# Two attention blocks in one kernel: free PSUM banks, reordered first slots and earlier constants

## The chip, the cores and the metric

One core of one Trainium2 chip. The metric is device microseconds of one execution, the median of several runs.

## The reference

For each of 16 batches, with C = 256 channels, 128 inner channels, N = 512 positions and D = 32 (weights omitted here):

```python
# first block
W  = theta(x)^T @ phi(ctx) / N
y  = (W @ g(ctx)^T)^T
x1 = batch_norm(w_w @ y + w_b) + x
# second block
q, k, v = Wq @ x1 + bq, Wk @ ctx + bk, Wv @ ctx + bv
out = v @ softmax(q^T k)^T + x1
```

## The kernel before, in words

The first block is reassociated: mt = g^T phi (128x128), t1 = mt times the scaled w_w, and wy = t1^T theta, so that W is never formed. Products that need more than one pass are done in halves: a value is rounded to a high part, the low part is what is left, and `split_product` (L856) adds up high x high, low x high and high x low. For C = 256 that is six matmul pairs of 128x512.

`pgv` is phi, g and v of one batch together, in four products (j = 0 to 3), each with a PSUM bank. ScalarE saves the high part of v (L440), then VectorE saves phi and g with their bias (L659) and the low part of v (L660) and so frees the bank. `theta` is one such product; its high part is saved by ScalarE (L467), its low part by VectorE (L688). `mt` and `t1` are short (L926, L934). `wy` is two products of three matmuls; VectorE adds the norm's shift `x1_bias` and x and stores `x1` (L700). `k` and `q` (L864) are saved in high and low parts (L424, L432, L669, L676), written to DRAM by SyncE's queue and read back as a stack of 96 rows (L266, L272). `scores` (L962) go to the four banks `s_ps`; VectorE takes each row's maximum (`shift`, L636), ScalarE the exponential and its sum (L445), and the shift makes a trip through DRAM as well (L286, L288). `transposed_scores` (L978) with the shift as a 97th row go to the same four banks; ScalarE takes the exponential (L455) and its high part (L459), VectorE the low part (L723). `attend` (L1017) adds 12 matmuls for each half of the channels in `pv_ps`; VectorE scales (L711), GpSimd adds x1 (`add_out`, L365).

The work is written as slots, one for each batch, and each engine runs its own list of a slot in the order written. Slot s has: for batch s pgv 2 and 3, theta, mt, t1, wy, k and q; for batch s+1 pgv 0 and 1; for batch s-1 the scores; for batch s-2 transposed scores and attend. Slots 0, 1, 14 and 15 are written out; slots 2 to 13 are a loop of three passes with four slots each (`run_slots`, L235). GpSimd does `add_out` of batch s-2, first half, then x_l of batch s+1 (L360), `add_out`, second half, then ctx_l of batch s+2 (L354). VectorE casts the high parts that these two subtract: x_h (L571) and ctx_h (L566). SyncE loads x of batch s+2 when x1 of batch s is stored, and the contexts of batches 0 to 3 at the start.

PSUM has eight banks: four `s_ps`, two `pv_ps` and two `ring_ps`. All of pgv, theta, mt, t1, wy, k and q go through the two rings:

```python
        BANKS = [["pgv2", "theta", "pgv0", "wy0", "pgv1"], ["pgv3", "mt", "t1", "wy1", "kq"]]
```

so that `project_pgv` and `project_theta` wait for the save of what lay in their ring. Ahead of slot 0 VectorE works out the norm's scale (`batch_norm_scale`, L588 to L593); the shift (`batch_norm_shift`, L596 to L599) and the scaling of w_w (`scale_ww`, L609) stand within VectorE's slot 0. TensorE's `prepare_weights` (L837, L842) transposes the scaled w_w.

## Time and profile before

| | us |
|---|---|
| median of three runs | 339.47 (339.27 to 340.15) |
| the profiled execution | 339.86 |
| its span, first to last instruction | 338.1 |
| TensorE busy in it | 315.6 (93%) |
| VectorE, ScalarE, GpSimd busy | 232.1, 172.6, 124.8 |

PE is TensorE's matmuls, PEld its weight loads, DVE VectorE, ACT ScalarE, POOL GpSimd, SP SyncE; SPq is SyncE's queue as it issues a transfer. "out<-in" are the tiles by the program's names, x2 the number of instructions drawn together. The time in brackets is the idle time ahead of an instruction and what ended it. A matmul's end is modelled, so that the distance from one start to the next tells more than its length.

### The profile page before, as it was taken

The page shows a single profiled execution, that of the slowest core. Times are in us where ns is not written, and L with a number is a line of the kernel's source. Part 1 is how long each engine was busy: PE and PEld are TensorE (multiplying, and loading weights), DVE is VectorE, ACT ScalarE, POOL GpSimd, SP SyncE. Part 2 cuts the span into 40 slices and gives each one's busy share as a digit, 9 for nine tenths or more (in the row PEclk, how much of TensorE's full clock was granted, in tenths as well). Part 3 has the DMA queues.
Part 4 walks back from the last instruction along what each step waited for, and adds up shares of the span by engine and source line. Part 5 has one row for each costly group of instructions (what it writes and reads, how often), then busy time and mean ns, then how long its engine had stood idle before and what let it go on. Part 6 is the DMA issues. An engine that isn't in the chain of part 4 may idle for free.

```text
span 338.1 us, 5545 instructions
## 1 busy us (share of the span) xinstructions
PE 315.6 (93%) x1811; PEld 242.0 (72%) x1811; DVE 232.1 (69%) x454; ACT 172.6 (51%) x405; POOL 124.8 (37%) x70
## 2 busy tenths in 40 slices
PE   6939879999999999999999999999999999998695
PEld 2727657777777777777778777777877777886384
DVE  6584665859676776859676776868676676857562
ACT  4612337465555547466455547456454647455730
POOL 2650220442709062451709063351808063321130
PEclk9998999999999999999999999999999999999879
DMA  7602225344454546264453545263453634062302
GB/s 262 235 0 78 64 81 152 103 106 153 119 180 71 167 122 171 94 123 141 120 175 71 163 118 177 91 137 130 111 179 72 166 117 118 23 139 91 94 31 95
DMA packets 33020, 40.92 MB, mean 121 GB/s; under 512 B 7551, under 2 KB 15999, under 8 KB 33006
## 3 DMA queue, kind: packets, MB, share of 16 engines
q1 hardware_dynamic: 32862, 40.74, 42.9%
q8 instruction: 7, 0.11, 0.2%
q14 instruction: 7, 0.06, 0.1%
q10 hardware_dynamic: 144, 0.01, 0.0%
HBM read 28.22 MB, written 12.51 MB: 120 GB/s over the span
## 4 chain that ended last, share of the span: by engine, by line
PE 77%; DVE 8%; DMA 7%; ACT 4%; SPq 2%; issue 2%
PE ring_ps L856 37%; PE pv_ps L1017 23%; PE ring_ps L864 4%; PE s_ps L978 4%; PE s_ps L962 4%; PE ring_ps L926 4%; DMA ctx_sb<-ctx_dram 2%; DVE phig L659 2%; DMA kq_st<-shift_dram 2%; ACT v_h L440 2%; DVE v_l L660 2%; DMA shift_dram<-shift 1%; DVE shift L636 1%; DMA kq_st<-kq_dram 1%; DVE x L700 1%
## 5 line engine op out<-in xcount | busy, mean ns | idle before, releaser
L365 POOL TENSOR_TENSOR out_sb<-scaled,x 128x512 f32<-128x512 f32 x30 | 48.2, 1606 | 171.4 <-DVE scaled L711 170.8
L440 ACT CAST v_h<-ring_ps 128x256 fp32r<-128x256 f32 x64 | 23.8, 372 | 83.7 <-PE ring_ps L856 83.7
L445 ACT ACTIVATE probs<-s_ps,shift 128x512 f32<-128x512 f32 x60 | 41.1, 689 | 43.0 <-DVE shift L636 43.0
L659 DVE TENSOR_TENSOR phig<-ring_ps,pack_a 128x256 f32<-128x256 f32 x64 | 27.0, 422 | 46.3 <-ACT v_h L440 46.3
L1017 PE MATMUL pv_ps<-pt_h,v_h 128*128 128x512 f32 x128 | 57.2, 447 | 1.3 <-ACT pt_h L459 1.3
L723 DVE TENSOR_TENSOR pt_l<-pt,pt_h 128x512 fp32r<-128x512 f32 x60 | 44.6, 745 | 11.1 <-ACT pt_h L459 11.1
L1017 PE MATMUL pv_ps<-pt_l,v_h 128*128 128x512 f32 x128 | 52.0, 406 | 0.0
L1017 PE MATMUL pv_ps<-pt_h,v_l 128*128 128x512 f32 x128 | 51.6, 403 | 0.0
L856 PE MATMUL ring_ps<-pgv_wh,ctx_h 128*128 128x512 f32 x128 | 42.5, 413 | 4.4 <-ACT pgv_wh L412 1.6
L360 POOL TENSOR_TENSOR x_l<-x_sb,x_h 128x1024 fp32r<-128x1024 f32 x16 | 38.8, 2424 | 19.9 <-DVE x_h L571 17.2
L856 PE MATMUL ring_ps<-pgv_wl,ctx_h 128*128 128x512 f32 x128 | 40.5, 398 | 0.2 <-DVE pgv_wl L626 0.2
L856 PE MATMUL ring_ps<-pgv_wh,ctx_l 128*128 128x512 f32 x128 | 40.3, 395 | 0.0
L354 POOL TENSOR_TENSOR ctx_l<-ctx_sb,ctx_h 128x1024 fp32r<-128x1024 f32 x15 | 36.1, 2406 | 8.4 <-DVE ctx_h L566 8.4
L459 ACT CAST pt_h<-pt 128x512 fp32r<-128x512 f32 x60 | 37.1, 619 | 1.3
L636 DVE TENSOR_REDUCE shift<-s_ps 128x1 fp32r<-128x512 f32 x60 | 37.2, 679 | 0.5 <-PE s_ps L962 0.5
L856 PEld LDWEIGHTS ring_ps<-pgv_wh,ctx_h 128*128 128x128 f32 x128 | 22.7, 190 | 16.2 <-issue 6.1
L455 ACT ACTIVATE pt<-s_ps 128x512 f32<-128x512 f32 x56 | 33.7, 602 | 1.1 <-PE s_ps L978 1.1
L1017 PEld LDWEIGHTS pv_ps<-pt_h,v_h 128*128 128x128 f32 x128 | 24.7, 193 | 8.8 <-issue 3.8
L711 DVE TENSOR_TENSOR scaled<-pv_ps,inv_all 128x512 f32<-128x512 f32 x30 | 20.5, 685 | 14.6 <-PE pv_ps L1017 14.6
L1017 PEld LDWEIGHTS pv_ps<-pt_l,v_h 128*128 128x128 f32 x128 | 24.6, 192 | 6.6 <-DVE pt_l L723 0.8
L856 PEld LDWEIGHTS ring_ps<-pgv_wl,ctx_h 128*128 128x128 f32 x128 | 24.0, 188 | 6.4 <-DVE pgv_wl L626 0.7
L856 PEld LDWEIGHTS ring_ps<-pgv_wh,ctx_l 128*128 128x128 f32 x128 | 24.1, 188 | 5.9
(101 smaller groups left out, 473.6 us busy)
## 6 DMA issues: line engine op xcount, KB each, us to landing
ctx_sb<-ctx_dram SPq DMA_DIRECT2D x16, 512.0 KB, 5.3
x_sb<-x_dram SPq DMA_DIRECT2D x16, 512.0 KB, 3.5
out_dram<-out_sb SPq DMA_DIRECT2D x32, 256.0 KB, 2.6
kq_st<-kq_dram SPq DMA_DIRECT2D x45, 128.0 KB, 3.2
kq_dram<-kq_parts SPq DMA_DIRECT2D x60, 64.0 KB, 2.1
inv_all<-inv_dram SPq DMA_DIRECT2D x15, 256.0 KB, 4.5
pgv_raw<-w_pgv_dram SPq DMA_DIRECT2D x1, 512.0 KB, 4.7
klast_all<-klast_dram SPq DMA_DIRECT2D x4, 128.0 KB, 2.7
```

The source lines that it names most:

```text
L354: nc.gpsimd.tensor_tensor(ctx_l[b.of2()][:], ctx_sb[b.of4()][:], ctx_h[b.of2()][:].bitcast(F32), ALU.subtract).then_inc(ctx_l_done, 1)
L360: nc.gpsimd.tensor_tensor(x_l[:], x_sb[a.of2()][:], x_h[:].bitcast(F32), ALU.subtract).then_inc(x_l_done, 1)
L365: nc.gpsimd.tensor_tensor(out_sb[b.of2()][:, c, :], scaled[:, c, :], x1[b.of4()][:, c, :], ALU.add).then_inc(out_saved, 1)
L440: nc.scalar.copy(v_h[a.of4()][:, j, :], bank(a, f"pgv{j}")[:, PG:]).then_inc(vh_saved, 1)
L445: nc.scalar.activation(probs[:, j, :], s_ps[j][:], ACT.Exp, bias=shift[:, j:j + 1].bitcast(F32), accum_out=rowsum[:, j:j + 1]).then_inc(ex ...
L455: nc.scalar.activation(pt[:, i, :], st_bank(b, i)[:], ACT.Exp).then_inc(expt_done, 1)
L459: nc.scalar.copy(pt_h[:, i, :], pt[:, i, :]).then_inc(pth_saved, 1)
L636: nc.vector.tensor_reduce(shift[:, j:j + 1], s_ps[j][:], AX_X, ALU.max, negate=True).then_inc(shift_done, 1)
L659: nc.vector.tensor_tensor(phig[:, j, :], src[:, 0:PG], bpg, ALU.add)
L723: nc.vector.tensor_tensor(pt_l[:, i, :], pt[:, i, :], pt_h[:, i, :].bitcast(F32), ALU.subtract).then_inc(ptl_saved, 1)
L856: last = nc.tensor.matmul(dst, stationary[i], moving[j], start=(n == 0 and m == 0), stop=(n == 2 and m == len(pairs) - 1))
L1017: last = nc.tensor.matmul(pv_ps[c][:], v[p][:, i, c * P:(c + 1) * P], pt_half[:, i, :], start=(step == 0), stop=(step == 3 * NT - 1))
```

## The change

Batches 0 to 2 take other banks (`first_banks`): those of the scores and of attend, while these are free. The waits for the rings' saves go with them, and some others come. The norm's shift and w_w's factor scale/N are worked out ahead of slot 0, and ScalarE multiplies w_w. The warm-up of the exponential's table on ScalarE stands behind the fourth save of v instead of the third. Slots 2 to 5 are written out and the loop has two passes. In slots 0 and 1 pgv 0 of the next batch stands ahead of t1, pgv 1 ahead of wy, and in slot 1 wy ahead of the scores. Slot 2 has an order of its own; slot 3 has theta ahead of the transposed scores. The diff, cut to its core (TensorE's and VectorE's slot 0 follow as rows instead). New lines 425 to 560 are ScalarE's, 610 to 840 VectorE's, those from 930 on TensorE's; within a slot's list a line with + and one with - of the same name is a move:

```diff
@@ -96,10 +96,19 @@
+        def first_banks(n):
+            return [dict(pgv0=ring_ps[0], pgv1=ring_ps[1], pgv2=s_ps[2], pgv3=s_ps[3], theta=pv_ps[0], mt=pv_ps[1],
+                         t1=pv_ps[1], wy0=s_ps[2], wy1=s_ps[3], kq=pv_ps[0]),
+                    dict(pgv1=ring_ps[1], theta=pv_ps[1]),
+                    dict(pgv1=pv_ps[0], pgv3=pv_ps[1], wy0=pv_ps[0], wy1=pv_ps[1])][n]
...
-            if is_static(batch, 0) and item == "pgv1":
-                return ring_ps[1]
-            return ring_ps[0 if item in BANKS[0] else 1]
+            usual = ring_ps[0 if item in BANKS[0] else 1]
+            for n in range(3):
+                if is_static(batch, n):
+                    return first_banks(n).get(item, usual)
+            return usual
@@ -230,9 +240,9 @@
-            slot(Batch(0, 0))
-            slot(Batch(0, 1))
-            with eng.Fori(1, B // 4) as quad:
+            for n in range(6):
+                slot(Batch(0, n))
+            with eng.Fori(2, B // 4) as quad:
@@ -415,6 +425,12 @@
+            def scale_ww():
+                act.wait_ge(ww_scale_done, 1)
+                for c in range(CK):
+                    nc.scalar.activation(ww_scaled[:, c, :], ww_raw[:, c, :], ACT.Copy,
+                                         scale=bn[:, 8, c:c + 1]).then_inc(ww_scaled_done, 1)
@@ -481,13 +497,14 @@
+                    scale_ww()
...
+                    save_v_high(s, 3)
...
-                    save_v_high(s, 3)
...
+                    save_v_high(s.plus(1), 0)
...
-                    save_v_high(s.plus(1), 0)
@@ -496,20 +513,48 @@
+                    save_v_high(s.plus(1), 0)
...
+                    save_v_high(s.plus(1), 1)
+                    exponential(b, 0)
+                    exponential(b, 1)
+                    save_k_high(s)
+                    save_q_high(s)
+                    exponential(b, 2)
+                    exponential(b, 3)
+                elif is_static(s, 2):
+                    save_v_high(s, 2)
+                    save_v_high(s, 3)
+                    save_theta_high(s)
+                    save_mt(s)
...
+                    save_t1_high(s)
+                    transposed_exponential(c, 0)
+                    save_pt_high(c, 0)
+                    transposed_exponential(c, 1)
+                    save_pt_high(c, 1)
+                    transposed_exponential(c, 2)
+                    save_v_high(s.plus(1), 1)
+                    save_pt_high(c, 2)
+                    transposed_exponential(c, 3)
+                    save_pt_high(c, 3)
+                    save_k_high(s)
+                    save_q_high(s)
...
-                    save_v_high(s.plus(1), 1)
-                    save_k_high(s)
-                    save_q_high(s)
...
-                    transposed_exponential(c, 0)
-                    save_pt_high(c, 0)
-                    transposed_exponential(c, 1)
-                    save_theta_high(s)
+                    if is_static(s, 3):
+                        save_theta_high(s)
+                        transposed_exponential(c, 0)
+                        save_pt_high(c, 0)
+                        transposed_exponential(c, 1)
+                    else:
+                        transposed_exponential(c, 0)
+                        save_pt_high(c, 0)
+                        transposed_exponential(c, 1)
+                        save_theta_high(s)
@@ -602,14 +647,6 @@
-            def scale_ww():
-                dve.wait_ge(pack_b_loaded, 16)
-                for c in range(CK):
-                    nc.vector.tensor_scalar(ww_scaled[:, c, :], ww_raw[:, c, :], scale[:, c:c + 1], 1.0 / N,
-                                            ALU.mult, ALU.mult).then_inc(ww_scaled_done, 1)
@@ -618,6 +655,8 @@
+            nc.vector.tensor_scalar(ww_scale, scale, 1.0 / N, None, ALU.mult).then_inc(ww_scale_done, 1)
+            batch_norm_shift()
@@ -755,21 +792,47 @@
+                    save_pgv(s.plus(1), 0)
...
-                    save_pgv(s.plus(1), 0)
-                    row_max(b, range(NT))
+                    split_high(s.plus(2))
+                    save_pgv(s.plus(1), 1)
...
-                    row_inverse(b)
-                    save_pgv(s.plus(1), 1)
+                    row_max(b, range(NT))
...
+                    row_inverse(b)
+                elif is_static(s, 2):
+                    save_pgv(s, 2)
+                    save_pgv(s, 3)
+                    save_theta_low(s)
+                    save_pgv(s.plus(1), 0)
+                    save_t1_low(s)
+                    for h in range(CK):
+                        save_x1(s, h)
+                    save_pt_low(c, 0)
+                    save_pt_low(c, 1)
+                    save_pgv(s.plus(1), 1)
+                    save_pt_low(c, 2)
+                    row_max(b, range(1))
+                    save_pt_low(c, 3)
+                    row_max(b, range(1, NT))
+                    save_k_low(s)
+                    save_q_low(s)
+                    split_x_high(s.plus(1))
+                    scale_out(c, 0)
+                    row_inverse(b)
+                    scale_out(c, 1)
...
-                    save_pt_low(c, 0)
-                    save_theta_low(s)
+                    if is_static(s, 3):
+                        save_theta_low(s)
+                        save_pt_low(c, 0)
+                    else:
+                        save_pt_low(c, 0)
+                        save_theta_low(s)
@@ -868,7 +931,8 @@
-                pe.wait_ge(x1_saved, count(a, CK, CK))
+                if not is_static(a, 0):
+                    pe.wait_ge(x1_saved, count(a, CK, CK))
@@ -888,17 +952,26 @@
-                    pe.wait_ge(thetal_saved, count(a.plus(-1), 1, 1))
-                elif j == 1 and not first:
+                    if is_static(a, 1) or is_static(a, 2):
+                        pe.wait_ge(pgv_saved, count(a.plus(-1), NT, NT))
+                    else:
+                        pe.wait_ge(thetal_saved, count(a.plus(-1), 1, 1))
+                elif j == 1 and is_static(a, 2):
+                    pe.wait_ge(kl_saved, 1)
+                    pe.wait_ge(ql_saved, 1)
+                elif j == 1 and is_static(a, 3):
+                    pe.wait_ge(pgv_saved, count(a, NT, 1))
+                elif j == 1 and not first and not is_static(a, 1):
                     pe.wait_ge(x1_saved, count(a.plus(-1), CK, 1))
-                elif j == 2:
-                    pe.wait_ge(pgv_saved, count(a, NT, 1 if first else 2))
-                elif j == 3 and first:
+                elif j == 2 and not first:
                     pe.wait_ge(pgv_saved, count(a, NT, 2))
-                elif j == 3:
+                elif j == 3 and not first and not is_static(a, 1) and not is_static(a, 2):
                     pe.wait_ge(kl_saved, count(a.plus(-1), 1, 1))
@@ -912,16 +985,21 @@
             def project_theta(a):
...
-                pe.wait_ge(pgv_saved, count(a, NT, 3))
                 if is_static(a, 0):
                     pe.wait_ge(wtheta_l_done, 1)
+                elif not is_static(a, 1):
+                    pe.wait_ge(pgv_saved, count(a, NT, 3))
                 split_product(bank(a, "theta")[:],
...
                                for kk in range(CK)]).then_inc(theta_ready, 1)
             def product_mt(a):
                 pe.wait_ge(pgv_saved, count(a, NT, NT))
+                if is_static(a, 2):
+                    pe.wait_ge(kl_saved, count(a.plus(-1), 1, 1))
+                    pe.wait_ge(ql_saved, count(a.plus(-1), 1, 1))
                 for j in range(NT):
@@ -937,7 +1015,7 @@
-                    if not is_static(a, LAST):
+                    if not (is_static(a, 0) or is_static(a, 2) or is_static(a, LAST)):
@@ -1039,19 +1117,41 @@
+                    project_pgv(s.plus(1), 0)
...
-                    project_pgv(s.plus(1), 0)
-                    scores(b)
+                    project_pgv(s.plus(1), 1)
...
+                    scores(b)
+                    project_k(s)
+                    project_q(s)
+                elif is_static(s, 2):
+                    project_pgv(s, 2)
+                    project_pgv(s, 3)
+                    project_theta(s)
+                    product_mt(s)
+                    project_pgv(s.plus(1), 0)
+                    product_t1(s)
+                    product_wy(s, 0)
+                    product_wy(s, 1)
+                    transposed_scores(c)
...
+                    for i in range(NT):
+                        for h in range(CK):
+                            attend(c, h, range(3 * i, 3 * i + 3))
+                        if i == 0:
+                            scores(b)
...
-                    transposed_scores(c)
-                    project_theta(s)
+                    if is_static(s, 3):
+                        project_theta(s)
+                        transposed_scores(c)
+                    else:
+                        transposed_scores(c)
+                        project_theta(s)
```

TensorE, slot 0, from theta on, before. t_h and t_l are t1's parts; the group with pgv_wh behind t1 is pgv 0 of batch 1.

```order
L856 MATMUL ring_ps<-x_h,wtheta_h 128x512 [waits wtheta_l_done,pgv_saved,x_l_done]
...
L837 MATMUL s_ps<-pack_a,ww_scaled 128x128 [waits ww_scaled_done,pack_a_loaded]
...
L926 MATMUL ring_ps<-phig 128x128 [waits pgv_saved]
...
L934 MATMUL ring_ps<-ww,mt 128x256 [waits ww_saved,mt_saved]
L856 MATMUL ring_ps<-pgv_wh,ctx_h 128x512 [waits thetal_saved,ctx_l_done]
...
L856 MATMUL ring_ps<-theta_h,t_h 128x512 [waits pgv_saved,t1h_saved,thetal_saved]
...
L856 MATMUL ring_ps<-theta_h,t_l 128x512 [waits t1l_saved]
...
L856 MATMUL ring_ps<-pgv_wh,ctx_h 128x512 [waits x1_saved]
```

The same place in the change:

```order
L919 MATMUL pv_ps<-x_h,wtheta_h 128x512 [waits wtheta_l_done,x_l_done]
...
L900 MATMUL s_ps<-pack_a,ww_scaled 128x128 [waits ww_scaled_done,pack_a_loaded]
...
L1004 MATMUL pv_ps<-phig 128x128 [waits pgv_saved]
...
L919 MATMUL ring_ps<-pgv_wh,ctx_h 128x512 [waits pgv_saved,ctx_l_done]
...
L1012 MATMUL pv_ps<-ww,mt 128x256 [waits ww_saved,mt_saved]
L919 MATMUL ring_ps<-pgv_wh,ctx_h 128x512 x2
...
L919 MATMUL s_ps<-theta_h,t_h 128x512 [waits t1h_saved,thetal_saved]
...
L919 MATMUL s_ps<-theta_h,t_l 128x512 [waits t1l_saved]
...
L927 MATMUL pv_ps<-x_0,pack_b 32x128 [waits pack_b_loaded,x1_saved]
```

pgv 0 and pgv 1 of batch 1 now stand ahead of wy, theta waits for no save, and pgv 0 waits for the saves of batch 0 instead of theta's.

VectorE, slot 0, from the third save of pgv on, before:

```order
L660 TENSOR_TENSOR v_l<-ring_ps,v_h 128x256
L609 TENSOR_SCALAR ww_scaled<-pack_b,bn 128x128 [waits pack_b_loaded]
...
L659 TENSOR_TENSOR phig<-ring_ps,pack_a 128x256 [waits vh_saved]
...
L571 CAST x_h<-x_sb 128x1024 [waits theta_ready,x_loaded1]
L566 CAST ctx_h<-ctx_sb 128x1024 [waits ctx_loaded2]
L630 COPY ww<-s_ps 128x256 [waits ww_ready]
L603 TENSOR_TENSOR q_bias<-vec,s_ps 128x1 [waits qv_ready]
L596 TENSOR_TENSOR bn<-vec 128x2
L597 TENSOR_TENSOR bn<-bn 128x2 [waits bn_steps]
L598 TENSOR_TENSOR bn<-bn,vec 128x2 [waits bn_steps]
L599 TENSOR_TENSOR x_bias<-bn,vec 128x2 [waits bn_steps]
L693 TENSOR_TENSOR t_l<-ring_ps,t_h 128x256 [waits t1h_saved,bn_steps]
L659 TENSOR_TENSOR phig<-ring_ps,pack_a 128x256 [waits vh_saved]
```

The same in the change, from the fourth save on:

```order
L699 TENSOR_TENSOR v_l<-s_ps,v_h 128x256
L669 COPY ww<-s_ps 128x256 [waits ww_ready]
L648 TENSOR_TENSOR q_bias<-vec,s_ps 128x1 [waits qv_ready]
L727 SCALAR_TENSOR_TENSOR theta_l<-pv_ps,vec,theta_h 128x512 [waits thetah_saved]
L616 CAST x_h<-x_sb 128x1024 [waits theta_ready,x_loaded1]
L698 TENSOR_TENSOR phig<-ring_ps,pack_a 128x256 [waits vh_saved]
...
L732 TENSOR_TENSOR t_l<-pv_ps,t_h 128x256 [waits t1h_saved]
L611 CAST ctx_h<-ctx_sb 128x1024 [waits ctx_loaded2]
L698 TENSOR_TENSOR phig<-ring_ps,pack_a 128x256 [waits vh_saved]
L699 TENSOR_TENSOR v_l<-ring_ps,v_h 128x256
L739 SCALAR_TENSOR_TENSOR x_0<-s_ps,x_bias,x_sb 128x512 [waits x_loaded0,wy_ready]
L739 SCALAR_TENSOR_TENSOR x_0<-s_ps,x_bias,x_sb 128x512 [waits wy_ready]
```

The scaling of w_w and the four steps of the norm (bn, x_bias) have left this stretch, and ctx_h of batch 2 stands behind t1's low part and ahead of the save of pgv 1 and of x1.

VectorE, the end of slot 2, in the loop, before:

```order
L636 TENSOR_REDUCE shift<-s_ps 128x1 [waits s_ready]
...
L711 TENSOR_TENSOR scaled<-pv_ps,inv_all 128x512 [waits inv_spread0]
L571 CAST x_h<-x_sb 128x1024 [waits theta_ready,x_loaded1]
L669 SCALAR_TENSOR_TENSOR kq_parts<-ring_ps,vec,kq_parts 128x128 [waits qh_saved]
L676 SCALAR_TENSOR_TENSOR kq_parts<-ring_ps,q_bias,kq_parts 128x128 [waits qh_saved]
...
L659 TENSOR_TENSOR phig<-ring_ps,pack_a 128x256 [waits vh_saved]
L660 TENSOR_TENSOR v_l<-ring_ps,v_h 128x256
L644 RECIPROCAL rowinv<-rowsum 128x4 [waits exp_done]
...
L711 TENSOR_TENSOR scaled<-pv_ps,inv_all 128x512 [waits pv_ready]
...
L566 CAST ctx_h<-ctx_sb 128x1024 [waits ctx_loaded0]
```

The same in the change, with the start of slot 3:

```order
L675 TENSOR_REDUCE shift<-s_ps 128x1 [waits s_ready] x3
L708 SCALAR_TENSOR_TENSOR kq_parts<-ring_ps,vec,kq_parts 128x128 [waits qh_saved]
...
L616 CAST x_h<-x_sb 128x1024 [waits theta_ready,x_loaded1]
L750 TENSOR_TENSOR scaled<-pv_ps,inv_all 128x512 [waits inv_spread0,pv_ready]
...
L750 TENSOR_TENSOR scaled<-pv_ps,inv_all 128x512 [waits pv_ready]
L611 CAST ctx_h<-ctx_sb 128x1024 [waits ctx_loaded0]
L698 TENSOR_TENSOR phig<-ring_ps,pack_a 128x256 [waits vh_saved]
L699 TENSOR_TENSOR v_l<-ring_ps,v_h 128x256
L698 TENSOR_TENSOR phig<-ring_ps,pack_a 128x256 [waits vh_saved]
```

In the loop x_h stands between the scaling of the first half and the low parts of k and q, and the second half's scaling and ctx_h come after the save of pgv 1. In the change x_h is ahead of both scalings, which stand close together, and the low parts of k and q and the save of pgv 1 are ahead of x_h.

## Rows read from the trace of the kernel before

**Rows 1.** Two stretches: busy time of each engine with instructions, granted clock, DMA share, GB/s:

```profile
24.00:26.00 2.00, 1.42 (x4) 1.18 (x5) 0.43 (x2) 0.00 (x0) 0.00 (x0) 0.59 0.00 0
70.00:90.00 20.00, 19.81 (x116) 15.55 (x115) 14.59 (x29) 11.37 (x28) 9.01 (x5) 1.00 0.45 126
```

**Rows 2.** The chain that ended last, pieces in order of time: start us, us, what:

```profile
44.31 3.29 DMA shift_dram<-shift
...
62.79 1.01 PE ring_ps L864 x32
...
66.81 2.81 PE ring_ps L856 x12
...
85.91 2.81 PE ring_ps L856 x12
...
276.98 2.81 PE ring_ps L856 x12
...
310.31 1.40 DMA shift_dram<-shift
```

**Rows 3.** TensorE's timeline: start us, us, engine, line, operation, [idle before <-releaser]:

```profile
9.04 0.64 PE L856 MATMUL ring_ps<-pgv_wh,ctx_h 128*128 128x512 f32 x2
...
15.49 0.38 PE L837 MATMUL s_ps<-pack_a,ww_scaled 128*128 128x128 f32 x2
...
16.04 1.16 PE L926 MATMUL ring_ps<-phig 128*128 128x128 f32 x8
...
18.85 0.67 PE L934 MATMUL ring_ps<-ww,mt 128*128 128x256 f32 x2 [1.65 <-DVE ww L630]
...
24.58 0.77 PE L856 MATMUL ring_ps<-theta_h,t_h 128*128 128x512 f32 x1 [3.66 <-DVE v_l L660]
...
27.27 0.87 PE L856 MATMUL ring_ps<-pgv_wh,ctx_h 128*128 128x512 f32 x2
...
30.33 0.74 PE L856 MATMUL ring_ps<-pgv_wh,ctx_h 128*128 128x512 f32 x2 [0.24 <-DVE v_l L660]
...
39.39 1.33 PE L962 MATMUL s_ps<-kq_st 96*128 96x512 f32 x4 [1.07 <-DMA kq_st<-kq_dram]
...
46.17 0.73 PE L856 MATMUL ring_ps<-pgv_wh,ctx_h 128*128 128x512 f32 x2 [0.24 <-DVE v_l L660]
...
71.79 1.05 PE L926 MATMUL ring_ps<-phig 128*128 128x128 f32 x8
...
72.60 0.48 PE L1017 MATMUL pv_ps<-pt_h,v_h 128*128 128x512 f32 x1
...
73.61 0.71 PE L856 MATMUL ring_ps<-pgv_wh,ctx_h 128*128 128x512 f32 x2
```

**Rows 4.** VectorE's timeline, 18 to 71 us:

```profile
18.68 1.94 DVE L596 TENSOR_TENSOR bn<-vec 128x2 f32<-128x2 f32 x1
...
20.65 2.27 DVE L597 TENSOR_TENSOR bn<-bn 128x2 f32<-128x2 f32 x1
...
22.95 0.16 DVE L598 TENSOR_TENSOR bn<-bn,vec 128x2 f32<-128x2 f32 x1
...
26.24 0.75 DVE L700 SCALAR_TENSOR_TENSOR x<-ring_ps,x_bias,x_sb 128x512 f32<-128x512 f32 x1 [1.81 <-PE ring_ps L856]
...
67.45 0.71 DVE L566 CAST ctx_h<-ctx_sb 128x1024 fp32r<-128x1024 f32 x1
```

**Rows 5.** GpSimd's timeline:

```profile
17.84 2.76 POOL L360 TENSOR_TENSOR x_l<-x_sb,x_h 128x1024 fp32r<-128x1024 f32 x1 [2.92 <-DVE x_h L571]
...
20.56 2.35 POOL L354 TENSOR_TENSOR ctx_l<-ctx_sb,ctx_h 128x1024 fp32r<-128x1024 f32 x1
...
65.21 2.40 POOL L360 TENSOR_TENSOR x_l<-x_sb,x_h 128x1024 fp32r<-128x1024 f32 x1
```

**Rows 6.** ScalarE's timeline, the save of v of batch 1:

```profile
32.03 0.37 ACT L440 CAST v_h<-ring_ps 128x256 fp32r<-128x256 f32 x1 [1.25 <-PE ring_ps L856]
```

**Rows 7.** SyncE's queue, k and q of batch 0 written to DRAM:

```profile
31.51 2.60 SPq L266 DMA_DIRECT2D kq_dram<-kq_parts  x4
```

23 lines of the change are left out of this document (11 added, 12 removed).

## The prediction

> **What bounds the kernel now.** I read the stretches first, then the chain, then TensorE's own timeline in the first two slots, then the engines it waits for there. From 70 to 90 us TensorE works 19.81 of 20 us at full clock, and the stretch from 24 to 26 shows a granted clock of 0.59, mostly the 1.2 GHz of its two levels, with 1.42 of 2 us busy [rows 1]. In the chain the slots are a clockwork: 66.81 to 85.91 is 19.10 us, and from 85.91 to 276.98 there are ten more of 19.11 [rows 2]. The first period lies in the loop's first pass through its code, most of the ten in later passes, so a fresh copy of a slot costs nothing in itself; and from slot 3 on nothing can be won by the edits. All that can move lies ahead of 66.8 us.
>
> TensorE's timeline shows how much that is [rows 3]. Six matmul pairs of one product (a "group") take 1.41 us, two groups 2.81; the k and q products of a batch take 1.01 [rows 2]. Slot 1 begins at 30.33 and slot 2 at 46.17. Between 9.04 and 30.33 stand seven groups, the prepared weights (15.49 to 16.04: 0.55), mt (71.79 to 72.60: 0.81), t1 (18.85 to the next start in the sequence, 0.3) and k and q: 7 x 1.41 + 0.55 + 0.81 + 0.3 + 1.01 = 12.5 us of work in 21.3 us. The rest is waiting: 1.65 us for wy's weights, 3.66 us ahead of the first wy product at 24.58, and, behind that idle time, 2.69 us for the two wy products (24.58 to 27.27) in place of 2 x 0.70 us at full clock: each product is three of the six matmuls of a group.
>
> Why TensorE stands still for 3.66 us is on VectorE [rows 4]. Two additions of 128x2 take 1.94 and 2.27 us. They end as GpSimd's two long subtractions end (17.84 + 2.76 = 20.60, 20.56 + 2.35 = 22.91) [rows 5]. Both operands of these additions are in SBUF. The cast at 67.45 begins under GpSimd's instruction that ends at 65.21 + 2.40 = 67.61, and ends 0.55 us after it, at 68.16. So I price VectorE's casts and its subtractions with two SBUF operands as held until GpSimd's instruction ends, plus 0.55 us of their own. The Trainium skill says the same of the pair ("SBUF — State Buffer", SBUF: two separate sides): whoever starts first has the shared port pair for the whole instruction. By it the change's earlier cast of the next context is delayed as below; without it the sum would be some 1.6 us shorter.
>
> **The change, part by part.**
>
> *Norm shift at once.* The four tiny steps and one new scaling step go ahead of ctx_l's first subtraction, at about 4.5 us. A step of 128x2 that finds GpSimd idle takes 0.16 (22.95) [rows 4]; with 0.04 from one to the next, five take 1.0 us and end near 5.5, where that subtraction starts now; it is held by GpSimd's half of the same work anyway. Cost 0, at most 0.1. Gain: the 1.94 + 2.27 us of VectorE at 18.68 are gone.
>
> *wy's weights on ScalarE.* Two copies of 128x128, each no longer than the 0.37 us of a 128x256 save [rows 6], fit behind the second save at 11.4, long before TensorE asks at 14.7. The two scalings leave VectorE. The table load of 1.28 us moves behind the fourth save; theta's save starts at 15.3 instead of 15.69, because theta itself is ready at 14.9. Cost 0: it is t1 and wy, four groups later, that need it.
>
> *Banks.* pgv2, pgv3 and theta of batch 0 no longer wait for a save; the groups run on from 9.04: theta at 13.3, weights 14.7, mt 15.2, pgv0 of batch 1 at 16.0, t1 17.5, pgv1 of batch 1 at 17.7, wy 19.1 to 20.5, k to 21.0. The new wait of pgv0 for all four saves of batch 0 is met at 14.7. Then q waits for x1. On VectorE the cast of context 2 is asked for at 19.1, after t1's save. GpSimd took up x_l of batch 1 at 17.4 (0.4 earlier than now [rows 5], as theta's save is) and holds the cast until 19.8; + 0.55, the save pair of pgv1 (0.75) and x1's two halves (1.40, each 0.75 with 0.1 of overlap [rows 4]) make 22.5. TensorE stands 1.4 to 1.5 us; slot 1 begins at **23.0**, 7.4 earlier than 30.33.
>
> *Slot 1.* pgv2, pgv3, theta without waits; mt at 27.2, pgv0 of batch 2, t1, pgv1 (in a bank of its own, behind k's and q's saves of batch 0 at 24.5, which are done), wy 31.1 to 32.5. Scores of batch 0 need k and q from DRAM: now 31.51 to 39.39 is 7.9 us [rows 3, 7]; q's low part is there at 24.5, so they can start at 32.4, just when wy ends. k waits for x1: the cast of context 3 is held by x_l of batch 2 until 31.9; + 0.55 + 0.75 + 1.40 = 34.6, a stall of 1.05. Slot 2 begins at **35.7** (now 46.17: 10.5 earlier).
>
> *Slot 2.* Its work is five groups, wy (1.41), mt, t1, k and q, the two score products (four matmuls of 0.235 each, 0.94) and 24 attend matmuls (5.64): 18.1 us. Three stalls by my walk. ScalarE is at two exponentials of batch 0 when pgv2 is ready, so theta's wait for the save costs 1.1. pgv0 of batch 3 follows mt and shares theta's bank: theta's two saves end 0.9 after mt. wy has no attend work ahead of it to cover t1's save: 0.95. With 0.05 at each restart 3.1, so attend ends at 35.7 + 18.1 + 3.1 = **56.9**; now the next slot's groups begin with the chain's piece at 66.81 [rows 2], 9.8 later. The shift's round trip (done at 37, back by 42 or 43) is covered by wy until 47.0.
>
> *Slot 3.* In the change GpSimd's order stays: add_out of batch 0, then x_l of batch 3. add_out waits for attend (pv) and starts at 57.3, 1.6 us; the cast of context 4, asked for at 57.9, gets in between (as the step that ended at 20.62 did between two GpSimd instructions [rows 4, 5]); x_l ends at 61.7. Theta, put first in this slot, is ready to run at 59.8: a stall of 2.05. Behind it transposed scores and mt; then the first pt_l subtraction is held by GpSimd's split of context 4 until 65.8, + 0.55, so pgv0 of batch 4 starts at 66.66. The same group starts at 73.61 now [rows 3]. Nothing behind it differs, so **6.95 us** stay. The waits that unrolling adds (attend for the scaled output, the scaled output for add_out) are met some 4 us early, since those instructions stand half a slot earlier.
>
> **Sum.** 339.86 for the profiled execution, which is 0.4 above the median of 339.47. 339.86 - 6.95 = 332.9, against the median **332.5 us**.
>
> **Rivals.**
> 1. *The DRAM trips are slower* (0.15). The load of x for batch 2 now starts 2.1 us before k's and q's writes (22.4 and 24.5), where it starts 3.2 before them now. The scores have no slack at 32.4. Bounds: nothing, or the 1.9 us by which a shift write right behind such a load is slower than one without it (3.29 at 44.31, right behind x of batch 3, against 1.40 at 310.31 [rows 2]). With the 1.05 of x1's stall as cover, 0.9 more: 333.4.
> 2. *The clock falls at the new stalls* (0.12). It fell once, behind 3.66 us of idle time, and not behind 1.65 [rows 1, 3]. The stall of 2.05 lies between. Price 2.69 - 1.40 = 1.3 and as much again if it comes twice: 333.8 to 335.1. The Trainium skill ("TensorE: Matmul & The Clock Gate", A second HAM failure mode) reports clocks that swing under short idle times as groups cycle through banks; the rows of this kernel's early slots show one fall only.
> 3. *Casts are not held* (0.12). The row at 67.45 is one case, and its hold was short. Then x1 comes 0.7 earlier in slot 0 and 0.9 in slot 1: 330.9.
> 4. *Slower: the stall of slot 3 recurs* (0.03). If GpSimd's late x_l were not caught up, every slot from 4 to 15 would pay; from 0.58 us a slot on (6.95 / 12) the kernel is slower, and at the full 2.05 it takes 332.5 + 24.6 = 357. Against it: in the usual order x_l ends at 67.61 and theta starts one group ahead of 71.79, 2.8 us later [rows 5, 3], because scaled is ready a quarter slot earlier.
> 5. *It doesn't do what it says* (0.04): slots 0 and 1 get faster, but slot 3 waits for a load or a trip that keeps its time. The contexts 0 to 3 are all asked for by 5 us, and x of batch 3 right after x1 of batch 1; I see no such wait. 338.5 to 339.5.
>
> **How the numbers follow.** Forecast 0.54, with errors of about 1.5 us either way in a walk of eight stalls. Leaving out the ends of rivals 2 and 3 and all of 4 and 5 gives 330.0 to 335.0. A measurement of this kernel can tell about 0.3% (1.0 us). Faster by more: 0.54 + 0.15 + 0.12 + 0.12 and a part of 5 = 0.95; within: 0.02; slower: 0.03.
>
> **What would show it.** TensorE's third pgv group of batch 1 at 23.0, of batch 2 at 35.7, of batch 3 at 56.9, and pgv0 of batch 4 at 66.7. VectorE: no step of 128x2 over 0.3 us; casts of contexts 2 and 3 longer than 1 us (not: rival 3). A stall of 2 us at theta of slot 3, ended by x_l. A granted clock of 1.00 from 12 to 66 us (not: rival 2). Scores of batch 0 released by the kq DMA later than 33 (rival 1). Periods of 19.1 from slot 4 on; longer ones, with GpSimd's x_l as releaser, would mean rival 4. The prediction is wrong if the fifth batch's pgv0 does not start between 64.2 and 69.2.

## The result, and the profile after the change

The changed kernel takes 330.00 us (median of four runs, 329.78 to 330.53), against 339.58 us for the kernel before in the same comparison (339.27 to 340.15): a ratio of 0.9718 with a 95% interval of 0.9700 to 0.9737. That is 9.6 us less. The forecast was 332.5, 7.0 less than the median of 339.47; the time lies on the lower edge of the range of 330.0 to 335.0. The profiled execution took 329.78 us with a span of 327.9 (before 339.86 and 338.1).

From the page of the changed kernel, busy times and the granted clock of the 40 slices:

```profile
PE 311.2 (95%) x1811; PEld 240.3 (73%) x1811; DVE 228.3 (70%) x453; ACT 172.8 (53%) x407; POOL 123.7 (38%) x70
...
PEclk9999999999999999999999999999999999999899
```

TensorE is busy 4.4 us less than before (315.6) though it has the same matmuls (in a second trace of each kernel it is 2.9 us, 313.2 against 316.1), and of the 40 slices of its clock one reads below nine tenths, at the end of the kernel.

TensorE's timeline of the changed kernel, slots 0 to 3, the lines that answer to [rows 3]:

```profile
14.49 0.38 PE L900 MATMUL s_ps<-pack_a,ww_scaled 128*128 128x128 f32 x2
...
20.71 0.64 PE L927 MATMUL pv_ps<-ctx_sb,pack_a 128*32 128x128 f32 x16
22.20 0.64 PE L927 MATMUL pv_ps<-x,pack_b 128*32 128x128 f32 x16 [0.85 <-DVE x L739]
22.78 0.73 PE L919 MATMUL ring_ps<-pgv_wh,ctx_h 128*128 128x512 f32 x2
...
34.38 0.65 PE L927 MATMUL ring_ps<-ctx_sb,pack_a 128*32 128x128 f32 x16 [0.64 <-DVE x L739]
...
35.39 0.73 PE L919 MATMUL ring_ps<-pgv_wh,ctx_h 128*128 128x512 f32 x2
...
39.45 0.70 PE L919 MATMUL ring_ps<-x_h,wtheta_h 128*128 128x512 f32 x2 [1.03 <-DVE v_l L699]
...
42.75 0.70 PE L919 MATMUL ring_ps<-pgv_wh,ctx_h 128*128 128x512 f32 x2 [0.77 <-DVE theta_l L727]
...
45.35 0.47 PE L919 MATMUL pv_ps<-theta_h,t_h 128*128 128x512 f32 x1 [0.55 <-ACT t_h L492]
...
61.51 0.73 PE L919 MATMUL ring_ps<-x_h,wtheta_h 128*128 128x512 f32 x2 [1.50 <-POOL x_l L370]
...
66.15 0.62 PE L919 MATMUL ring_ps<-pgv_wh,ctx_h 128*128 128x512 f32 x2
```

The prepared weights run at 14.49 with no wait, and pgv 0 of batch 1 follows at 15.95, ahead of wy. Slot 1 begins at 22.78 (before 30.33), slot 2 at 35.39 (46.17), slot 3 at 57.05 (66.65), and pgv 0 of batch 4 starts at 66.15 (73.61). The stall of 3.66 us is gone. Of what is left up to here the larger ones are six: q for x1 0.85, k for x1 0.64, then in slot 2 theta 1.03, pgv 0 of batch 3 0.77 and wy 0.55, and in slot 3 theta 1.50 for x_l.

VectorE in the same kernel, against [rows 4]:

```profile
5.24 0.16 DVE L644 TENSOR_TENSOR x_bias<-bn,vec 128x2 f32<-128x2 f32 x1
...
15.24 0.15 DVE L648 TENSOR_TENSOR q_bias<-vec,s_ps 128x1 f32<-128x1 f32 x1
...
19.02 1.14 DVE L611 CAST ctx_h<-ctx_sb 128x1024 fp32r<-128x1024 f32 x1
20.09 0.41 DVE L698 TENSOR_TENSOR phig<-ring_ps,pack_a 128x256 f32<-128x256 f32 x1
...
31.06 1.29 DVE L611 CAST ctx_h<-ctx_sb 128x1024 fp32r<-128x1024 f32 x1
...
57.85 1.37 DVE L611 CAST ctx_h<-ctx_sb 128x1024 fp32r<-128x1024 f32 x1
...
65.07 0.69 DVE L762 TENSOR_TENSOR pt_l<-pt,pt_h 128x512 fp32r<-128x512 f32 x1 [0.38 <-ACT pt_h L475]
```

The norm's last step ends at 5.40, ahead of the long subtraction; behind `q_bias` at 15.24 no step of 128x2 stands any more. The rows of 1.14, 1.29 and 1.37 us are casts of 128x1024, which take 0.68 us where nothing holds them.

GpSimd, against [rows 5]:

```profile
17.22 2.40 POOL L370 TENSOR_TENSOR x_l<-x_sb,x_h 128x1024 fp32r<-128x1024 f32 x1 [2.62 <-DVE x_h L616]
...
29.39 2.41 POOL L370 TENSOR_TENSOR x_l<-x_sb,x_h 128x1024 fp32r<-128x1024 f32 x1 [6.77 <-DVE x_h L616]
...
57.38 1.29 POOL L375 TENSOR_TENSOR out_sb<-scaled,x 128x512 f32<-128x512 f32 x1 [22.58 <-DVE scaled L750]
58.63 2.82 POOL L370 TENSOR_TENSOR x_l<-x_sb,x_h 128x1024 fp32r<-128x1024 f32 x1
...
75.17 1.62 POOL L375 TENSOR_TENSOR out_sb<-scaled,x 128x512 f32<-128x512 f32 x1 [10.12 <-DVE scaled L750]
```

Each of the three long casts ends 0.54 to 0.55 us after a GpSimd instruction: 17.22 + 2.40 = 19.62 and the cast 20.16, 31.80 and 32.35, 57.38 + 1.29 = 58.67 and 59.22. `add_out` took 1.29 us; x_l behind it took 2.82 in place of 2.41, with the cast getting in between. In slot 4 the order is the other way round: VectorE's cast of x starts at 74.95 and takes its 0.68 us, `add_out` starts under it at 75.17 and takes 1.62.

ScalarE, the scaling of w_w:

```profile
11.32 0.70 ACT L431 ACTIVATE ww_scaled<-pack_b,bn 128x128 f32<-128x128 f32 x2
```

The chain of waits, the two groups at the start of slots 4, 5, 7 and 14, against [rows 2]:

```profile
78.39 2.80 PE ring_ps L919 x12
...
97.50 2.80 PE ring_ps L919 x12
...
135.63 2.80 PE ring_ps L919 x12
...
268.95 2.80 PE ring_ps L919 x12
```

97.50 - 78.39 is 19.11, as before; 268.95 - 135.63 is 133.32, seven periods of 19.05. The periods were to be the same. Those of slots 4 and 5, which are written out, are (19.11 and 19.10); the loop's, from slot 6 on, take 19.03 to 19.08.

Last, two stretches at the end, where only one batch's attend is left. The changed kernel:

```profile
308.00:312.00 4.00, 3.00 (x7) 1.74 (x6) 1.46 (x3) 4.00 (x12) 0.00 (x0) 0.57 0.51 133
312.00:316.00 4.00, 3.87 (x13) 2.40 (x14) 3.33 (x9) 1.26 (x4) 0.00 (x0) 1.00 0.00 0
```

The same place in the kernel before, 8.7 us later:

```profile
316.00:320.00 4.00, 3.23 (x8) 1.55 (x7) 1.60 (x3) 4.00 (x10) 0.00 (x0) 0.74 0.59 131
320.00:324.00 4.00, 3.48 (x9) 2.38 (x9) 2.64 (x7) 1.95 (x6) 0.00 (x0) 0.50 0.00 0
```

Columns as in [rows 1]: the number before the DMA share is the granted clock. Both kernels fall to the lower level of 1.2 GHz there. The low stretch is longer in the trace of before.

Where the 10.2 us of span went, by the starts of the same matmul in the two traces:

| TensorE reaches | before | after | gain so far |
|---|---|---|---|
| third pgv group of batch 1 (slot 1) | 30.33 | 22.78 | 7.55 |
| of batch 2 (slot 2) | 46.17 | 35.39 | 10.78 |
| of batch 3 (slot 3) | 66.65 | 57.05 | 9.60 |
| pgv 0 of batch 4 | 73.61 | 66.15 | 7.46 |
| slot 4 | 85.75 | 78.23 | 7.52 |
| slot 14 | 276.81 | 268.79 | 8.02 |
| slot 15 | 296.39 | 288.31 | 8.08 |
| last transposed scores | 314.62 | 305.93 | 8.69 |
| last matmul | 334.03 | 324.31 | 9.72 |
| end of the span | 338.1 | 327.9 | 10.2 |

So 7.46 us come where 6.95 were forecast, and 2.7 from places where the forecast had nothing: 0.6 in slots 4 to 15, 0.6 between slot 15 and the last transposed scores (their wait for the shift's trip was 0.93 and is 0.37), 1.0 in the matmuls behind them, 0.5 behind the last matmul. All of these are differences of one pair of traces. The experiments ask first what these are, and then whether the steps ahead of them work as the prediction says.

### The profile page after: what moved, and what is told of

Its sections match the earlier page's. It is cut to its first block, busy times and chain, and to the rows that moved or that the text cites. A ratio compares the mean times of both kernels' runs of the same rounds, so it can differ in the third digit from the quotient of the medians.

```text
span 327.9 us, 5378 instructions
## 1 busy us (share of the span) xinstructions
PE 311.2 (95%) x1811; PEld 240.3 (73%) x1811; DVE 228.3 (70%) x453; ACT 172.8 (53%) x407; POOL 123.7 (38%) x70
## 4 chain that ended last, share of the span: by engine, by line
PE 78%; DVE 10%; ACT 6%; issue 2%; DMA 2%; POOL 1%; DVEq 0%; POOLq 0%
PE ring_ps L919 37%; PE pv_ps L1095 23%; PE ring_ps L927 4%; PE s_ps L1056 4%; PE ring_ps L1004 4%; PE s_ps L1040 3%; DVE phig L698 2%; DVE v_l L699 2%; ACT v_h L456 2%; DVE shift L675 2%; PE pv_ps L919 1%; DVE x L739 1%; ACT pt L471 1%; POOL x_l L370 1%; ACT probs L461 1%
## 5 line engine op out<-in xcount | busy, mean ns | idle before, releaser
L375 POOL TENSOR_TENSOR out_sb<-scaled,x 128x512 f32<-128x512 f32 x30 | 47.2, 1574 | 178.1 <-DVE scaled L750 177.0
L456 ACT CAST v_h<-ring_ps 128x256 fp32r<-128x256 f32 x60 | 22.4, 373 | 71.6 <-PE ring_ps L919 71.6
L698 DVE TENSOR_TENSOR phig<-ring_ps,pack_a 128x256 f32<-128x256 f32 x60 | 25.3, 422 | 41.6 <-ACT v_h L456 41.4
L1095 PE MATMUL pv_ps<-pt_l,v_h 128*128 128x512 f32 x128 | 51.3, 401 | 0.0
L919 PE MATMUL ring_ps<-pgv_wh,ctx_h 128*128 128x512 f32 x120 | 39.2, 408 | 2.8 <-ACT pgv_wh L422 1.3
L919 PE MATMUL ring_ps<-pgv_wl,ctx_h 128*128 128x512 f32 x120 | 37.6, 395 | 0.1
L919 PE MATMUL ring_ps<-pgv_wh,ctx_l 128*128 128x512 f32 x120 | 37.7, 395 | 0.0
L919 PEld LDWEIGHTS ring_ps<-pgv_wh,ctx_h 128*128 128x128 f32 x120 | 21.3, 189 | 12.1 <-issue 6.5
L1095 PEld LDWEIGHTS pv_ps<-pt_h,v_l 128*128 128x128 f32 x128 | 24.5, 191 | 4.1
L919 PEld LDWEIGHTS ring_ps<-pgv_wl,ctx_h 128*128 128x128 f32 x120 | 22.5, 188 | 5.7 <-DVE pgv_wl L665 0.5
```

The costliest lines, as they stand in the source:

```text
L375: nc.gpsimd.tensor_tensor(out_sb[b.of2()][:, c, :], scaled[:, c, :], x1[b.of4()][:, c, :], ALU.add).then_inc(out_saved, 1)
L456: nc.scalar.copy(v_h[a.of4()][:, j, :], bank(a, f"pgv{j}")[:, PG:]).then_inc(vh_saved, 1)
L698: nc.vector.tensor_tensor(phig[:, j, :], src[:, 0:PG], bpg, ALU.add)
L919: last = nc.tensor.matmul(dst, stationary[i], moving[j], start=(n == 0 and m == 0), stop=(n == 2 and m == len(pairs) - 1))
L1095: last = nc.tensor.matmul(pv_ps[c][:], v[p][:, i, c * P:(c + 1) * P], pt_half[:, i, :], start=(step == 0), stop=(step == 3 * NT - 1))
```

## Experiments

Times are medians; "before" and "after" are the two given kernels, and every ratio is to the kernel before on the same chip. In all jobs together the kernel before ran between 337.8 and 341.0 us, a wider band than its first three runs showed, so the positions of TensorE in the traces are the finer measure where an effect is under 1 us. They need a common zero: pgv 1 of batch 0 starts at 8.95 in the first trace of the changed kernel and at 9.10 in its second, and in the versions below anywhere up to 9.43, though it stands ahead of all that their edits touch in slots 0 to 2. Where this matters, the distance from there is given as well.

### Does the end belong to the change? The same two kernels once more

> The kernel before once more, for a second trace of its end. Open is what the changed kernel gained behind its slot 15: 1.6 us between the last start of slot 15 and the last matmul, of which 1.0 us goes with a low granted clock that lasted 6.5 us here and 3 us there. Theory 1 (chance): the low clock begins and ends elsewhere from execution to execution; this trace shows a different length, and the distance from the transposed scores at 314.6 to the last matmul differs by over 0.3 us from 19.4. Theory 2 (set by the program): 19.4 within 0.1, clock 0.50 from 320 to 324 again.

340.09 us (one execution). From the last transposed scores to the last matmul: 19.47 us, in the first trace 19.41. Alone this looks as if the long tail belonged to the kernel before.

> The changed kernel once more. Both theories: ratio 0.972 to the kernel before. Theory 1 (the end is chance): from the transposed scores of batch 14 to the last matmul not 18.4 us as in the first trace, but off by over 0.3. Theory 2: 18.4 within 0.1. pgv 0 of batch 4 starts at 66.2 within 0.3 either way.

331.13 us (330.32 to 331.14), ratio 0.9743 [0.9702, 0.9783]. Everything up to the last transposed scores stands within 0.2 us of the first trace (22.91, 35.52, 57.20, 66.32, 78.40, 306.08). Behind it the same instructions take 19.61 us in place of 18.38. The stretches:

```profile
308.00:312.00 4.00, 2.99 (x7) 1.28 (x6) 1.56 (x3) 4.00 (x11) 0.00 (x0) 0.73 0.62 135
312.00:316.00 4.00, 3.72 (x9) 2.80 (x10) 3.18 (x8) 1.41 (x4) 0.00 (x0) 0.50 0.00 0
```

At 312 to 316 the clock is 0.50 where the first trace of the same program had 1.00. The tail's length is chance, then: over all 14 traces of this study it lies between 18.38 and 19.88 us. About 1.0 us of the first pair's 10.2 is luck of the two profiled executions; with the second pair the span's difference is 338.3 - 329.3 = 9.0, and the medians' differences are 9.6 in the first comparison and 8.8 in this one (339.94 - 331.13).

The two other pieces at the end agree in both traces of a kernel, and yet no order or wait of the change accounts for them. From the last matmul to the end of the span it is 4.07 us in both traces of before and 3.59 and 3.61 in after; unroll_only and shift_early_only, with one edit each far from there and before's own last slots, show 3.57 and 3.59 already. The last wait for the shift's trip (0.93 and 0.91 before, 0.37 and 0.43 after) lies between 0.37 and 1.22 us over the versions of the changed kernel below. What sets either stays open.

### What shortens slots 4 to 15?

The changed kernel's `bn` has nine rows in place of eight, so every tile placed behind it in SBUF lies elsewhere. The kernel before with this alone (nothing uses the ninth row):

```diff
-        bn = sb("bn", [P, 8, CK])
+        bn = sb("bn", [P, 9, CK])
```

> The kernel before with the tile bn one row longer and nothing else: all tiles behind it in SBUF lie elsewhere, as in the changed kernel. Open is why two groups behind each other start 1.39 to 1.40 us apart in every slot of the changed kernel's traces and 1.41 in those of before, and why its loop's periods are 19.03 and not 19.11 (0.6 to 0.8 us in all). Theory 1 (where the operands lie): 1.39 to 1.40 and 19.03 here too; 0.8 us less over the kernel. Theory 2 (something else, such as what runs beside): 1.41 and 19.11, the time as before.

338.70 us (337.39 to 339.68, 12 runs) against 339.56 (17 runs), ratio 0.9972 [0.9955, 0.9988]. The chain of waits, slots 4 and 14:

```profile
85.78 2.80 PE ring_ps L856 x12
...
276.12 2.80 PE ring_ps L856 x12
```

(276.12 - 85.78) / 10 = 19.03 us a slot, 19.11 before [rows 2]. Twelve slots by 0.07 to 0.08 make 0.9 us, what the median shows. No instruction, order or wait differs. So the place of the tiles in SBUF moves TensorE's pace by 0.4%, and the changed kernel has this shift too: between slots 4 and 14 it gains 0.50 us (0.69 in the second pair of traces). Which tile's place matters, and whether another shift does the same, wasn't tried.

### The parts, one by one

**The norm's shift alone, in the kernel before:**

```diff
             batch_norm_scale()
+            batch_norm_shift()
...
-                    batch_norm_shift()
```

> The kernel before with its norm's shift worked out ahead of slot 0 and nothing else. Theory (VectorE's 128x2 additions are held by GpSimd's instructions and with them t1's low part, the save of pgv 0 and wy): the low part of t1 ends at 20.4 instead of 23.8, the first wy product starts at 22.2 instead of 24.58, at full clock (1.4 us for both, not 2.7), and slot 1 starts 3.3 us earlier; 3.3 us less in all (336.3 against 339.6). Rival (the trips through DRAM take the gain back in slots 1 and 2): under 1.5 us.

335.27 us (334.50 to 337.04), ratio 0.9886 [0.9851, 0.9921]: by the ratio 3.9 us less, where 3.3 were expected. Slot 1 starts at 26.77, 3.56 earlier, and slot 3 at 62.52, 4.1 earlier; the idle time ahead of wy is 1.34 us in place of 3.66, and from 16 to 30 us the granted clock is 1.00, so that wy runs at full pace. From the start of wy to slot 1 it is 4.70 us here and 5.75 before, so 1.05 of the 3.56 comes with the clock. This one line brings, alone, some 40% of the whole gain.

**The shift back at its old place, in the changed kernel:**

```diff
             nc.vector.tensor_scalar(ww_scale, scale, 1.0 / N, None, ALU.mult).then_inc(ww_scale_done, 1)
-            batch_norm_shift()
...
                     save_pgv(s.plus(1), 0)
+                    batch_norm_shift()
                     save_t1_low(s)
```

> The changed kernel with the four steps of the norm's shift in slot 0 again, behind the save of pgv 0 of batch 1. Theory (held by GpSimd): the first step starts at 18.7 and ends with GpSimd's x_l at 19.6, the others are free; t1's low part is 1.6 us late, wy's third product stalls by about 1.1 us, and x1 comes about 1.4 us later: 1.0 to 1.5 us more in all. Rival (no hold, four steps of 0.2): wy not late, x1 by 0.0 to 0.3: under 0.3 us more.

331.84 us (331.53 to 332.10), ratio 0.9780 [0.9736, 0.9824]; slot 1 starts at 23.93, 1.15 later, and slot 15 is 1.3 later. Of the 1.15 us, 0.19 stand at pgv 0 of batch 1 already (16.14 against 15.95), ahead of the four steps. VectorE:

```profile
18.87 0.80 DVE L641 TENSOR_TENSOR bn<-vec 128x2 f32<-128x2 f32 x1
...
20.09 0.16 DVE L644 TENSOR_TENSOR x_bias<-bn,vec 128x2 f32<-128x2 f32 x1
20.29 0.42 DVE L730 TENSOR_TENSOR t_l<-pv_ps,t_h 128x256 fp32r<-128x256 f32 x1
20.63 0.68 DVE L611 CAST ctx_h<-ctx_sb 128x1024 fp32r<-128x1024 f32 x1
```

Only the first of the four tiny steps is held (0.80 us, until 0.02 after GpSimd's end at 19.65), the others take 0.16. They delay t1's low part from 18.69 to 20.29, and TensorE stands 0.73 us for it within wy. Some of it is given back, since the cast behind now runs free in 0.68 us in place of 1.14. So the early shift is worth 3.6 us in the kernel before, where its steps met two GpSimd instructions and the clock fell, and 1.0 with the other edits made. Gains of parts don't add up.

**The slots written out, in the kernel before:**

```diff
-            slot(Batch(0, 0))
-            slot(Batch(0, 1))
-            with eng.Fori(1, B // 4) as quad:
+            for n in range(6):
+                slot(Batch(0, n))
+            with eng.Fori(2, B // 4) as quad:
```

> The kernel before with slots 2 to 5 written out and a loop of two passes, in the old order. Theory: nothing, within 0.3 us, periods of 19.10 in slots 3 to 5 as in the loop. Rival 1: the slots written out lack the loop's register instructions and are shorter, up to 0.2 us each: 0.5 to 0.8 us less. Rival 2: more code to load costs 0.5 us or more.

339.55 us (337.89 to 342.35, 10 runs), ratio 1.0015 [0.9987, 1.0044]: nothing that the time shows. In the trace slots 3 to 6 take 19.15 or 19.16 us each, where 19.10 were expected, and the later ones 19.11 to 19.15; with slots 4 and 5 of the changed kernel (19.11 and 19.10, against 19.03 to 19.08 in its loop) this hints at a small price of slots written out, some 0.05 us each, but slot 6 stands in the loop here, and the cause is open. The trace shows by chance something else, on TensorE:

```profile
18.57 0.67 PE L934 MATMUL ring_ps<-ww,mt 128*128 128x256 f32 x2 [1.65 <-DVE ww L630]
18.89 1.19 PE L856 MATMUL ring_ps<-pgv_wh,ctx_h 128*128 128x512 f32 x2
...
24.30 0.47 PE L856 MATMUL ring_ps<-theta_h,t_h 128*128 128x512 f32 x1 [2.51 <-DVE v_l L660]
```

In four traces of programs with this same slot 0 (before, before again, before_bn9 and this one), the clock fell once near here. In three it fell behind the long idle time, and wy ran at half pace. Here it fell behind the stall of 1.65, during pgv 0 (granted clock 1.00 from 18 to 19 us, 0.57 from 19 to 20, 0.50 from 20 to 22); by 24.30 it was up again, and the group behind wy starts 1.78 us after wy, not 2.69. Slot 1 starts at 29.00, 1.33 us earlier than in before. In shift_early_only, with the same stall of 1.65, it fell nowhere. The prediction's reading "behind 3.66 us, not behind 1.65" was drawn from one trace and doesn't hold.

**Batch 0's pgv 2 and 3 in the rings again, in the changed kernel:**

```diff
-            return [dict(pgv0=ring_ps[0], pgv1=ring_ps[1], pgv2=s_ps[2], pgv3=s_ps[3], theta=pv_ps[0], mt=pv_ps[1],
+            return [dict(pgv0=ring_ps[0], pgv1=ring_ps[1], theta=pv_ps[0], mt=pv_ps[1],
...
+                elif j == 2 and first:
+                    pe.wait_ge(pgv_saved, count(a, NT, 1))
+                elif j == 3 and first:
+                    pe.wait_ge(pgv_saved, count(a, NT, 2))
```

> The changed kernel with pgv 2 and pgv 3 of batch 0 back in the two rings and behind the saves of pgv 0 and pgv 1. Theory (theta of batch 0 sets theta's save, x_l of batch 1 and the cast behind it, and so x1): theta starts 0.8 us later (13.9 for 13.1) and all behind it moves by 0.8: 330.8 against 330.0. Rival (hidden by the stall of q for x1): under 0.2 us more.

331.93 us (331.16 to 332.61), ratio 0.9777 [0.9732, 0.9823]. Slot 1 starts 1.09 us later, slot 3 1.08 later. But pgv 1 of batch 0, ahead of the edit, starts at 9.43 and not at 8.95, 0.48 of it. The two free banks are worth the remaining 0.6 us, for 0.8 expected, with nothing given back.

**The casts of contexts 2 and 3 behind x1 and the row maxima, in the changed kernel** (slot 0; in slot 1 likewise, behind `row_max`):

```diff
                     save_t1_low(s)
-                    split_high(s.plus(2))
                     save_pgv(s.plus(1), 1)
                     for h in range(CK):
                         save_x1(s, h)
+                    split_high(s.plus(2))
```

> The changed kernel with the casts of contexts 2 and 3 on VectorE behind x1 (slot 0) and behind the row maxima (slot 1). Theory (the casts are held by GpSimd's x_l, and x1 behind them): x1 of batch 0 ends 1.1 us earlier, q's stall of 0.85 is gone; x1 of batch 1 earlier as well, k's stall of 0.64 gone; slot 2 starts 1.4 us earlier and so does everything behind it: 1.4 us less in all (328.6). Rival (the trips of k, q and the shift through DRAM become the bound): 0.3 to 0.9 us less, with scores waiting for kq_st.

330.88 us (330.54 to 331.09), ratio 0.9752 [0.9708, 0.9796]. Slot 1 starts at 22.78 as in after, slot 2 at 35.02, 0.37 earlier. TensorE came to this place later, though, for no reason of the edit: pgv 1 of batch 1 starts at 17.90, in after at 17.66. Counted from there slot 1 comes 0.24 us earlier and slot 2 0.6, where 1.4 were expected. VectorE in slot 0:

```profile
20.08 0.42 DVE L698 TENSOR_TENSOR phig<-ring_ps,pack_a 128x256 f32<-128x256 f32 x1 [0.73 <-ACT v_h L456]
...
20.75 1.40 DVE L739 SCALAR_TENSOR_TENSOR x<-s_ps,x_bias,x_sb 128x512 f32<-128x512 f32 x2
22.07 0.68 DVE L611 CAST ctx_h<-ctx_sb 128x1024 fp32r<-128x1024 f32 x1
```

The cast is no longer held (0.68 us at 22.07), but x1 starts at 20.75 as it did behind the held one. With the cast gone, VectorE stands 0.73 us for ScalarE's high part of v, the save of pgv 1, and starts it at 20.08, in after at 20.09. In slot 1 the same wait is 0.73 long and ends at 31.88 instead of 32.27. So the hold is real and its price in the chain was small: 0.24 and 0.37 us.

**Transposed scores ahead of theta in slot 2, in the changed kernel** (TensorE's order alone):

```diff
                     project_pgv(s, 3)
+                    transposed_scores(c)
                     project_theta(s)
...
-                    transposed_scores(c)
                     project_pgv(s.plus(1), 1)
```

> The changed kernel, in slot 2 TensorE's transposed scores of batch 0 ahead of theta, as in the loop; ScalarE's and VectorE's lists stay. Theory (the shift's trip through DRAM is not back): the transposed scores wait until 40.9 (the stack of the shift is issued at 38.2 and takes 2.5), theta starts at 41.9 instead of 39.45, and 0.9 of this is given back where the transposed scores stood: 1.5 us more at slot 3's start. Rival (slot 3 waits for GpSimd's x_l behind attend anyway): x_l moves with attend, so nothing is given back; if something else held x_l, the end would be the same as in the changed kernel.

333.36 us (332.10 to 333.68), ratio 0.9815 [0.9767, 0.9862]. Slot 3 starts 3.14 us later, twice what was expected. TensorE:

```profile
41.00 1.91 PE L1056 MATMUL s_ps<-kq_st 97*128 97x512 f32 x4 [2.56 <-DMA kq_st<-shift_dram]
42.70 1.05 PE L919 MATMUL ring_ps<-x_h,wtheta_h 128*128 128x512 f32 x2
...
44.97 1.05 PE L1004 MATMUL ring_ps<-phig 128*128 128x128 f32 x8
```

The shift's trip ends a stall of 2.56 us, which is the expected part, and behind it the clock is at its lower level: the granted clock from 41 to 44 us is 0.54. Four transposed scores and theta take 3.97 us (41.00 to 44.97), 2.43 at full pace (61.51 to 63.94 in after's slot 3). The extra 1.5 us is the clock. Having wy cover the shift's trip is thus the edit of slot 2 that pays.

**GpSimd's x_l of batch 3 ahead of `add_out` of batch 0, in the changed kernel** (slot 2):

```diff
             def slot(s):
+                if is_static(s, 2):
+                    split_x(s.plus(1))
                 if at_least(s, 2):
                     add_out(s.plus(-2), 0)
-                if at_most(s, B - 2):
+                if at_most(s, B - 2) and not is_static(s, 2):
                     split_x(s.plus(1))
```

> The changed kernel, in slot 2 GpSimd's x_l of batch 3 ahead of add_out of batch 0. Theory (add_out, which waits for attend, holds x_l and theta of batch 3): x_l runs from 56.6 to 59.0, theta starts at 59.9 and not at 61.5, without idle time. Behind it the first pt_l of slot 3 is asked for at 63.4 and is held by ctx_l of batch 4 until 64.5, + 0.55: pgv 0 of batch 4 starts at 65.3 for 66.15, 0.85 less in all. Rival (VectorE's hold does not apply there): the whole 1.6 us.

330.92 us (329.83 to 331.48), ratio 0.9731 [0.9702, 0.9761]. TensorE in slot 3:

```profile
60.50 0.70 PE L921 MATMUL ring_ps<-x_h,wtheta_h 128*128 128x512 f32 x2 [0.42 <-DVE v_l L701]
...
65.36 0.62 PE L921 MATMUL ring_ps<-pgv_wh,ctx_h 128*128 128x512 f32 x2
...
70.96 1.32 PE L1042 MATMUL s_ps<-kq_st 96*128 96x512 f32 x4 [0.40 <-DMA kq_st<-kq_dram]
```

Theta's stall is 0.42 us and no longer x_l's, and pgv 0 of batch 4 starts 0.8 us earlier, as expected. The subtraction that it waits for is held here: it is 0.94 us long from 64.03 and ends 0.55 after GpSimd's ctx_l (62.04 + 2.38 = 64.42). By slot 4 the gain is gone (78.22 against 78.23): the scores now wait for k and q from DRAM, and the next attend starts at 72.12 as in after. SyncE's queue of the same kernel:

```profile
60.86 0.34 SPq L312 DMA_DIRECT2D out_dram<-out_sb  x1
61.30 2.52 SPq L276 DMA_DIRECT2D kq_dram<-kq_parts  x4
...
65.30 3.51 SPq L282 DMA_DIRECT2D kq_st<-kq_dram  x3
```

The store of the output stands ahead of k's and q's write in the queue and waits for `add_out`. It is issued at 60.86 instead of 58.70, and the write behind it at 61.30 instead of 59.14. This alone doesn't cost the gain: in the last experiment below the store stands as late against TensorE's pgv 0 (4.50 us ahead of it in both), and the scores don't wait. What differs is that the three loads back took 3.51 us to issue here, 1.78 in after and 1.58 there; why is open.

**ScalarE's exponentials 2 and 3 of batch 0 behind the saves of pgv 2 and 3, in the changed kernel** (`row_inverse` moves along on VectorE):

```diff
                     save_q_high(s)
-                    exponential(b, 2)
-                    exponential(b, 3)
                 elif is_static(s, 2):
                     save_v_high(s, 2)
+                    exponential(c, 2)
                     save_v_high(s, 3)
+                    exponential(c, 3)
                     save_theta_high(s)
```

> The changed kernel, on ScalarE the saves of v of pgv 2 and 3 of batch 2 ahead of exponentials 2 and 3 of batch 0, and VectorE's 1/rowsum behind the saves. Theory (theta of batch 2 waits for a save that stands behind two exponentials): theta starts at 38.4 instead of 39.45; slot 3 starts 1.0 us earlier, and as x_l moves with attend, 1.0 us less in all. Rival (the shift's or the second kq trip becomes the bound): under 0.5 us, with transposed scores or scores waiting for kq_st.

330.54 us (328.84 to 330.96), ratio 0.9714 [0.9681, 0.9747]. Theta in slot 2 starts at 38.68, 0.77 earlier, with no stall drawn; slot 3 starts at 56.25 and pgv 0 of batch 4 at 65.36, both 0.8 earlier, and the gain is there at slot 15 (287.43 against 288.31). As pgv 1 of batch 0 starts 0.32 us later here (9.27 against 8.95), the edit is worth 1.1 us, near the 1.0 expected. The time can't tell it from the changed kernel's: the intervals overlap, and the profiled execution had the longest tail of all (19.88).

### The three together

> The changed kernel with x_l first, the exponentials behind and the casts behind x1 and the row maxima. If the three gains add up: 0.4 + 1.0 + 0.85 = 2.25 us less than the changed kernel at the start of pgv 0 of batch 4 (63.9 for 66.15), the end by as much up to the 1.2 us by which its length varies. If they share a wait: 1.2 us or less.

With the casts behind, x_l first and the exponentials behind in one kernel: 328.77 us (327.54 to 329.89, 6 runs), ratio 0.9683 [0.9659, 0.9707]; the profiled execution's span is 325.7, with a tail of 18.38. TensorE:

```profile
38.00 0.70 PE L921 MATMUL ring_ps<-x_h,wtheta_h 128*128 128x512 f32 x2 [0.23 <-DVE v_l L701]
...
63.77 0.62 PE L921 MATMUL ring_ps<-pgv_wh,ctx_h 128*128 128x512 f32 x2
```

Pgv 1 of batch 0 starts at 8.95, as in after, and pgv 0 of batch 4 at 63.77, 2.4 us earlier, where 2.25 were expected if the three add up; slot 15 starts at 286.05, 2.3 earlier. Here the scores of batch 2 don't wait (68.81 to 69.75), with the output's store as late in the slot as in xl_first; the loads back took 1.58 us to issue. By TensorE's positions it is the fastest version of the study. Its interval overlaps after's own (0.9700 to 0.9737, and 0.9702 to 0.9783 the second time), so by the medians alone the 1.2 us between the two are likely, not certain.

## Why the prediction held, step by step

The time lies in the range, but at its edge: the gain is 9.6 us (8.8 the second time), not 7.0. The walk through slots 0 to 3 gave 7.5 of it; the rest came from places for which the sum had nothing, and a part of that is chance. Undone one by one were the norm's shift, two of batch 0's banks, the place of the transposed scores in slot 2 and the written-out slots. What the order of slots 0 and 1 and the other banks bring is read from positions and not shown by a run.

**Norm shift at once: right in mechanism.** The five steps cost nothing (4.58 to 5.40, and the long subtraction starts at 5.43), and shift_late and shift_early_only show that their old place cost 1.0 to 3.6 us.

**wy's weights on ScalarE: no cost in the trace.** 0.70 us for the two at 11.32, and the weights ran at 14.49 without a wait. No run changed this part alone.

**Slot 0 and 1: right, with both stalls overstated.** Slot 1 was forecast at 23.0 and began at 22.78, slot 2 at 35.7 and began at 35.39. The stall of q was 0.85, not 1.4 to 1.5: x1 was stored at 22.15, not 22.5, and TensorE came to q 0.3 us later than the walk had it. That of k was 0.64, not 1.05, by the same two causes. The casts were held as priced (1.14 and 1.29 us, ending 0.54 and 0.55 after GpSimd). By the Trainium skill ("SBUF — State Buffer", SBUF: two separate sides) the instruction that started first keeps the shared port pair to its end; the three rows agree. But casts_behind shows that the hold decided 0.24 and 0.37 us, not the 0.7 and 0.9 that rival 3 gives. The step that failed is the price of the alternative: without the hold VectorE is next held by ScalarE's save of v, which the walk left out.

**Slot 2: two errors that cancelled.** The stalls were 1.03, 0.77 and 0.55, together 2.35, where 2.95 were forecast. The rest took 19.3 us (57.05 - 35.39 - 2.35), where the sum had 18.1 and 0.15. Two of the stalls are followed by a first pair that takes 0.53 and 0.54 us in place of 0.46, wy took 1.63 with a second short wait within it, mt 1.05 instead of 0.81, t1 0.6 instead of 0.3, and the last pair of pgv 3 0.63 instead of 0.46. These last three stand ahead of a stall and are counted here to their modelled ends. Their prices were read as distances between starts, where other work follows at once, and here none does. The slot took 21.66, forecast 21.2.

**Slot 3: right, and the largest term too high.** Theta stood 1.50 us for x_l, not 2.05. `add_out` was priced at 1.6 us, which is its mean over the kernel (1.57 after), and 23 of the 30 start under a cast of VectorE's, as the one at 75.17 does. At this place it started first, the cast waited for it, and it took 1.29. The walk to 66.66 came out at 66.15. VectorE's first low part was not held until 65.8 + 0.55 as forecast: with both additions shorter GpSimd ends at 62.66 + 2.39 = 65.05, and the subtraction that starts at 65.07 takes 0.69. Sum of the term: 7.46, not 6.95.

**"Nothing behind it differs": this step failed.** Nothing in the program's order does, and yet 0.50 to 0.69 us come between slots 4 and 14 from a tile of two more elements, as before_bn9 shows in the kernel before. The forecast looked for instructions and waits, and the diff's ninth row of `bn` was in plain view as a change of addresses. A fresh copy of a slot may not be quite free either (19.15 us in unroll_only for 19.10). A further 0.6 comes from a shorter wait for the shift's trip ahead of the last transposed scores and 0.5 from behind the last matmul; no order or wait of the change accounts for either, and the causes are open.

**The tail: chance that the forecast's sum can't hold.** 1.0 us of the first pair's difference is the clock.

**The rivals.** The DRAM trips (rival 1) never ended a wait on TensorE in slots 1 to 3. The clock (rival 2) stayed at full speed from 12 to 66 us, in both traces of the changed kernel and in those of six of its seven versions; the seventh, ts_first, with a stall of 2.56 us, shows that it can fall behind such a wait, for 1.5 us, near the 1.3 given. The condition in this rival, that it fell behind 3.66 us and not behind 1.65, came from one trace and doesn't hold (unroll_only), so its chance of 0.12 had less ground than it seemed. The casts (rival 3) were held. The stall of slot 3 (rival 4) didn't come back: over the whole kernel the idle time of theta's first matmuls that x_l ended is 1.5 us, and slot 3 has all of it. Rival 5 fell with the positions.

## What to carry to other kernels

A tiny operation on a shared resource costs what it waits for, not what it computes: four steps of 128x2 cost 3.6 us where they stood and nothing ahead of the first long instruction, so here the constants belong before it. When a walk moves work away from its neighbours, price short products and restarts bare, and ask of each hold what comes next if it were gone; two of this case's experiments removed a wait and found the next one directly behind it (ScalarE's save in casts_behind, k's and q's trip in xl_first). For effects under 1 us compare positions of the same instruction in two traces, counted from one that stands ahead of the edit (without this rings_back showed 1.1 us for 0.6, and casts_behind hid 0.24), and take a second trace of each kernel, since a single pair credited the change with a whole microsecond of luck.

## What the runs showed of the hardware that was not expected

- The place of the tiles in SBUF moves TensorE's pace: 19.03 in place of 19.11 us a slot, 0.9 us in 339, with two more elements a partition ahead of them and nothing else changed (before_bn9). Other versions with the same nine rows show 19.03 to 19.08 in the loop.
- The clock's low stretch is not a fixed answer to a stall. With the same slot 0 it fell behind 3.66 us of idle time in three traces and behind 1.65 in one (unroll_only), with the same 1.65 and a shorter second stall not at all (shift_early_only), and at the end of the kernel it cost up to 1.5 us more in one execution than in another. The Trainium skill ("TensorE: Matmul & The Clock Gate", A second HAM failure mode) reports swings of the clock when the array idles for short times; the stalls of 0.55 to 1.50 us in slots 0 to 3 of the changed kernel brought none in the two traces of it.
- A 128x512 addition on GpSimd takes 1.26 to 1.29 us where no cast of VectorE's is running at its start (57.38, 61.41 and the last five in the changed kernel), and 1.60 to 1.72 in the other 23, 1.57 on the mean of all 30. At 75.17 (1.62) a cast had begun 0.22 us earlier.
- A 128x2 step on VectorE that met GpSimd's instruction was held 0.80 us and the three behind it ran at 0.16 (shift_late); in the kernel before the first and another each lasted until such an instruction's end [rows 4, 5].
